# Lookup parts moved from the first batch's scan to behind the second scan

## What was changed

The five parts counted in the first batch's 16 steps are counted at "last" instead, which then has nine. The total at the end of "last" is 93 before and after. The total at the start of the second scan falls from 79 to 74, and at its end from 89 to 84.

```diff
 ROUTER_PARTS = (4, 0)
 F_PARTS = [3, 3, 6]
 SCAN_PARTS = (2, 0, 4, 0)
-N_PARTS = ([0, 1, 0, 1, 1, 0, 0, 0, 0, 1, 0, 1, 0, 0, 0, 0],
+N_PARTS = ([0] * SS,
            [0, 0, 0, 1, 1, 1, 1, 1, 1, 1, 1, 1, 0, 1, 0, 0])
-LAST_PARTS = 4
+LAST_PARTS = 9
 GATE_PARTS = 4
```

## The computation

```python
    def step(x, t):                       # selective scan, 256 steps, 512 channels, 16 states
        a_t, b_t, c_t, u_t = t
        x = a_t * x + b_t * u_t[..., None]
        y = jnp.einsum('bn,bhn->bh', c_t, x) + D * u_t
        return (x, y)
...
    def _ghost_linear(x, idx, lut):
        w = lut[idx]
        return jnp.einsum('bsh,oh->bso', x, w)
    gate = _ghost_linear(x, gate_idx, lut)      # 1376 x 512
    up = _ghost_linear(x, up_idx, lut)
    h = jax.nn.silu(gate) * up
    return _ghost_linear(h, down_idx, lut)
```

## Baseline

| | |
|---|---|
| time, median of 3 (lowest, highest) | 491.2 us (491.11, 491.67) |
| profiled execution: its time, span of its slowest core | 487.93 us, 486.2 us |
| busy, share of the span: PE, VectorE (DVE), ScalarE (ACT), GpSimd (POOL) | 74%, 87%, 62%, 40% |
| COPY_PREDICATED of 128x1024 and narrower (L203) | 68 into lu_leaf, mean 1384 ns; 51 into lu_w, mean 1283 ns |
| granted TensorE clock, 300 to 320 us / 380 to 390 us / 400 to 470 us | 0.50 / 0.66 / 1.00 |
| VectorE busy, 320 to 390 us / 400 to 410 us | 9.1 to 9.9 us of each 10 / 6.76 us of 10 |

### Profiler output for the unedited kernel

One profiled execution on the slowest core, in us unless ns is written; L12 is line 12 of the kernel. 1 busy time (PEld: TensorE's weight loads), 2 busy tenths in 40 slices (PEclk: granted clock), 3 DMA queues, 4 the chain that ended last, 5 costly groups with the idle time before them and its releaser, 6 DMA issues.

```text
span 486.2 us, 5573 instructions; the slowest of 8 cores (480.6 to 486.2 us)
## 1 busy us (share of the span) xinstructions
PE 358.9 (74%) x1880; PEld 258.9 (53%) x1880; DVE 420.6 (87%) x583; ACT 303.6 (62%) x421; POOL 192.2 (40%) x152
## 2 busy tenths in 40 slices
PE   0006778598699698898783755468988489998997
PEld 0006778573664463434363634466877378885442
DVE  3999998888598888687999999999999977999972
ACT  1126987699199256456795856455666617999830
POOL 4899920401003101101299867697668710000000
PEclk9999879589899899799957585575999789999999
DMA  6910000549010107611100001000000101120002
GB/s 138 250 51 1 1 1 1 152 148 326 24 44 0 43 1 231 213 44 30 32 0 2 1 0 44 0 1 1 1 1 1 43 1 28 33 70 22 0 1 86
DMA packets 8476, 25.18 MB, mean 52 GB/s; under 512 B 2688, under 2 KB 3328, under 8 KB 6912
## 3 DMA queue, kind: packets, MB, share of 16 engines
q1 hardware_dynamic: 8448, 24.82, 17.7%
HBM read 23.77 MB, written 1.05 MB: 51 GB/s over the span
## 4 chain that ended last, share of the span: by engine, by line
PE 23%; DVE 16%; issue 10%; POOL 3%; ACT 3%; POOLq 0%; DVEq 0%; ACTq 0%
PE PS L1837 10%; DVE sc_states L1626 8%; PE PS L1849 8%; POOL sc_states L1401 2%; PE PS L1817 2%; DVE lu_w L203 1%; DVE sc_states L1635 1%; DVE lu_leaf L203 1%; PE PS L618 1%; ACT PS L1483 1%; POOL sc_states L1393 1%; DVE sc_xn L645 1%; DVE sc_dt L1600 1%; PE PS L1783 0%; DVE sc_th L1665 0%
## 5 line engine op out<-in xcount | busy, mean ns | idle before, releaser
L190 ACT ACTIVATE lu_leaf<-lu_word,lu_lut,lu_step 128x1024 f32<-128x1024 uint8 (+2 forms) x119 | 138.5, 1197 | 32.5 <-DVE lu_leaf L203 15.5
L1393 POOL TENSOR_TENSOR sc_states<-sc_du,sc_bs 128x1024 f32<-128x1024 f32 x31 | 77.6, 2510 | 38.9 <-ACT sc_bs L1464 23.0
L203 DVE COPY_PREDICATED lu_leaf<-lu_word,lu_leaf 128x1024 f32<-128x1024 uint8 (+2 forms) x68 | 91.7, 1384 | 1.5 <-ACT lu_leaf L190 1.4
L1626 DVE TENSOR_TENSOR_SCAN sc_states<-PS,sc_states 128x512 f32<-128x512 f32 x64 | 74.4, 1207 | 2.4 <-ACT PS L1483 2.4
L1483 ACT ACTIVATE PS<-sc_dt,sc_A 128x256 f32<-128x256 f32 x128 | 54.7, 467 | 30.1 <-DVE sc_states L1626 28.3
L598 PE MATMUL PS<-s_QB,lu_w 128*32 128x64 f32 x512 | 34.4, 239 | 46.5 <-ACT s_QB L428 36.0
L1817 PE MATMUL PS<-ident,sc_states 128*128 128x128 f32 x256 | 48.2, 352 | 27.4 <-POOL sc_states L1401 27.4
L203 DVE COPY_PREDICATED lu_w<-lu_word,lu_leaf 128x1024 f32<-128x1024 uint8 (+2 forms) x51 | 65.3, 1283 | 2.3 <-ACT lu_w L190 0.9
L1817 PEld LDWEIGHTS PS<-ident,sc_states 128*128 128x128 f32 x256 | 41.6, 186 | 32.8 <-POOL sc_states L1401 31.8
L598 PEld LDWEIGHTS PS<-s_QB,lu_w 128*32 128x32 f32 x512 | 33.9, 124 | 46.8 <-POOL lu_w L309 36.0
L1401 POOL TENSOR_TENSOR sc_states<-sc_states,sc_cs 128x1024 f32<-128x1024 f32 x16 | 40.3, 2517 | 5.1 <-DVE sc_states L1626 4.7
(11 more groups left out here) (235 smaller groups left out, 624.3 us busy)
## 6 DMA issues: line engine op xcount, KB each, us to landing
lu_word<-in_idx SPq DMA_DIRECT2D x15, 512.0 KB, 3.8
home<-in_W SPq DMA_DIRECT2D x6, 1024.0 KB, 11.3
home<-in_w_attn SPq DMA_DIRECT2D x4, 1024.0 KB, 13.1
w<-in_W SPq DMA_DIRECT2D x2, 1024.0 KB, 15.3
out_h<-h SPq DMA_DIRECT2D x4, 256.0 KB, 2.1
ff_b<-in_b SPq DMA_DIRECT2D x2, 256.0 KB, 3.8
lu_word<-in_idx SPq DMA_DIRECT2D x1, 384.0 KB, 3.2
s_xc<-in_xc SPq DMA_DIRECT2D x1, 256.0 KB, 4.4
```

The lines of the kernel that those rows point to most:

```text
L190: eng.activation(out, self.bit(c, 0), ACT.Identity, bias=self.lut[:, 2 * j:2 * j + 1], scale=self.step16[:, j:j + 1]).then_inc(self.leaf_r, 1)
L203: eng.copy_predicated(part(to), self.bit(c, bit + 1), part(src)).then_inc(self.merged, 1)
L1393: eng.tensor_tensor(bu[:, m % RING], du[:, p], bs[:, m % RING, :].unsqueeze(1).broadcast_to([P, KB, SEQ]), ALU.mult).then_inc(bu_s, 1)
L1626: eng.tensor_tensor_scan(x, a[:, half, :], x, 0.0, ALU.mult, ALU.add).then_inc(scan_s, 1)
```

## Measured

The kernel needs nearly the same time, 0.5% more.

The kernel became slightly slower: the ratio of its times to those of the kernel before is 1.005, with a 95% interval of 1.0027 to 1.0074, which is 1.3 to 3.6 us of 491.2 us; the middle is 2.5 us. The median of all 22 runs is 491.8 us, and 491.3 us for the kernel before beside it. The ratio goes by fast runs alone; in slow ones some cores go at a lower clock, and as later batches have many of them, of the kernel before too, the experiments are read by the lengths of stages and by the spans of cores whose mean granted clock was 0.86 or more.

What follows compares the result with a forecast made beforehand. The prediction took VectorE as close to the bound in the first scan and TensorE as setting the end in the tail. Its terms, -5.2 + 0.7 + 5.1 + 0.7 = +1.3 us, gave 492.5 us, range 489.0 to 496.0 us.

Steps and rivals of the forecast that it cites:

- The first scan, -5.2 us foretold: First scan, VectorE close to the bound: five merges of 8.1 us together leave, of which 5.2 us are saved.
- a loop over the other engines: First scan: GpSimd over TensorE to ScalarE, for which VectorE still waited 0.25 us behind the first merge.
- The first merge: First of the five merges in the first scan, 1.38 us long: its removal probably saves nothing.
- the few tenths per merge: First scan: each merge but the first loses a few tenths of its saving to waits for ScalarE.
- The second scan, +0.7 us foretold: Second scan: it gains one merge on VectorE, eight and a mask where it had seven and a mask, for 0.7 us.
- the price of half a merge: Second scan: the added merge counted at about half its length, since another step loses one; 0.7 us.
- TensorE standing still, 5.1 us foretold: Behind the second scan: block 9 needs chunk 9 whole, so TensorE waits for nearly all of four merges, 5.1 us.
- The clock, 0.7 us foretold as a guess: Behind the second scan: TensorE's pause may cost clock besides, 0.7 us.
- The prediction's way to a faster kernel: First scan gives back all 8.1 us, tail costs 5.1, second scan 0.7: 488.9 us; chance of faster 0.25.

## Review

### Why the prediction had the direction right and half of the size

**The cause of the outcome.** Five merges (COPY_PREDICATED on VectorE, which put the looked-up weights together) left the first scan, which gave back 6.0 us, and four of them came to the stretch behind the second scan, which became 8.1 us longer; the second scan itself gained one merge and 0.6 us. The sum, +2.7 us of stages, less 0.2 us by which the first scan began earlier, is the +2.5 us of the result. Of the 8.1 us, 5.6 us are the later start of block 9 on TensorE, the first block that needs the late weights, and 2.4 us are that block's own lengthening at the low clock.

**The first scan, -5.2 us foretold, -6.0 us measured (5.3 us on the slowest core).** The size held, and the reason for it only in part. The prediction put all that would not come back of the 8.1 us down to VectorE's waits for ScalarE, through a loop over the other engines. The first merge was called free by that loop, and it was: the scan behind it began at the same point of the stage, with a wait of 1.50 us for ScalarE in place of 0.25 us. But in sum the waits of this scan's scan instructions for ScalarE fell, from 2.1 to 1.0 us in the mean of the cores. What kept the rest is that other instructions of VectorE came to stand beside a multiplication on GpSimd: a normalisation and a subtraction became 2.0 us longer each, and another instruction 1.3 us shorter. In the mean of the cores 7.9 us of merges went (what overlaps the instruction before is not counted), 0.9 us of waits went, and 2.8 us of these instructions came, which makes the 6.0 us. That this came out near the few tenths per merge that were taken off is luck.

**The second scan, +0.7 us foretold, +0.6 us measured, but not for the reason given.** It is not the price of half a merge. In the mean of the cores the eight merges of after take 12.9 us together where the seven of before took 14.2 us, and the mask of the index words, which stands with them, 0.55 us in place of 1.8 us, since less of them fell beside multiplications on GpSimd (on the slowest cores the three longest merges were 2.7, 3.4 and 3.0 us before, 2.3 us the longest after). Three waits for ScalarE of 1.0 to 1.2 us, where there had been one of 0.8 us, took the place of that time; on the slowest cores the scan was even 0.7 us shorter. With the first scan's five merges made in the second scan instead, its length rose by 12.6 us: a merge there costs from 1.3 to 3.5 us by where it falls. The Trainium skill, page "SBUF — State Buffer", section "SBUF: two separate sides", calls the port pair that VectorE and GpSimd share an exclusive lock: of a GpSimd instruction that reads SBUF and a VectorE instruction with two inputs in SBUF, the later one fully blocks. The trace agrees, with 3.45 us for a merge behind a multiplication of 2.53 us and 1.29 us without one.

**TensorE standing still, 5.1 us foretold, 5.6 us measured.** The step held: block 9 started when its fourth merge was done, 5.69 us after the last transpose on the slowest core. On four of the cores the start, counted from the end of the second scan, was 5.1 us later than in the kernel before, as foretold. On the four others block 8, the block ahead of the merges, still ran at a granted clock of 0.50 for most of its time and took 5.5 to 5.6 us, so that the merges behind its gating, and block 9 with them, came 1.05 us later still; in the mean that is the other 0.5 us.

**The clock, 0.7 us foretold as a guess, 2.4 us measured.** That a pause may cost clock was rightly foreseen, but its price came from no row, and this is the term that was mis-sized. It was 1.7 us too small, the first scan's gain 0.8 us too small to the other side, and so the sum came out at +1.3 us in place of +2.5 us. While TensorE stood for 5.7 us, the granted clock fell to 0.50, and it stayed there for about 5 us after the products had begun, so that nearly all of block 9 ran at 1.2 GHz: 6.37 us for sixteen products that took 3.62 us before. With six matmuls in the gap whose product is not used, and nothing else altered, the clock stayed at 1.00, the block took 3.69 us, and the stretch behind the scan lost 2.1 to 2.7 us of its length on like cores. The Trainium skill, page "TensorE: Matmul & The Clock Gate", section "What's actually happening", has the throttled state as the default, which activity releases; this trace agrees, with 0.50 behind the pause and 1.00 behind the products.

**What the prediction left out.** It took TensorE as what bounds the stretch behind the scan, and the merges as a delay to it. They also delay VectorE and ScalarE, whose stream of merges and of leaves (the pieces that ScalarE makes for the merges) runs along with the products until near the end, and in which VectorE also gates each finished block. With the block that needs the late weights put one place later, TensorE's stand fell from 5.7 to 1.6 us, and only 2 to 4 us of the 8.1 us came back: on the best cores the stretch behind the second scan was 96.8 us, 3.9 us over the kernel before, and TensorE waited 3.06 us for the gating of the last blocks in place of 1.27 us. On two cores the block now in its place took 1.7 us longer at the low clock, and the end did not move. So there are two paths: TensorE's, with the stand and the low clock, sets the end of the changed kernel, and behind it lies the stream's, which is late by 3.9 us and is left when the first is shortened. In the stream VectorE waits 2.96 us for ScalarE, which has leaves to make before the tanh of that block, and is busy from there on; how the 3.9 us divide between VectorE's merges and ScalarE's leaves was not measured apart.

**The other side.** The prediction's way to a faster kernel, 488.9 us, would have needed all 8.1 us of the first scan's merges back and nothing lost by the clock; 6.0 us came back, and the clock took 2.4 us.

### What to carry to other kernels

Before work moves from a busy stage to a later one, ask for each of its results who consumes it next: the four merges were needed by the second block of products behind the scan and cost their whole length there, while the stage they came from gave back 6.0 of its 8.1 us of merges. Price a stand of TensorE with the restart: here the restart at half clock was nearly half as dear as the stand. When instructions leave an engine, look at what those that stay will run beside: here two of them came to stand behind GpSimd. And when an idle time is taken away, follow the other engines to the end, since the same move can have delayed a second path too: here about half of the loss was left on it.

### What the runs showed of the hardware

- In some executions of one chip the granted clock of the gated net stood at 0.81, neither 0.50 nor 1.00, on most cores: sixteen products took 4.38 us, 3.62 us at 1.00, and the kernel before took 512.7 us in the median there. In stretches of 1 us:

```profile
424.00:425.00 1.00, 1.00 (x6) 0.81 0.00 0
425.00:426.00 1.00, 1.00 (x5) 0.81 0.00 0
```

The Trainium skill, page "TensorE: Matmul & The Clock Gate", section "Seeing it yourself", tells of a peak-current limiter that takes a die to 13/16 of the clock, 81.2%, when several of its cores run dense matmuls. The measured 0.81 agrees in its value. Its reach differs in one execution here: cores 4 and 5 had 0.81 in the gated net, and cores 6 and 7 of the same die 1.00. The kernel before ran this stretch at 1.00 on all its cores in its own profile, and what decides between them is open.

- A merge that began behind a multiplication on GpSimd took up to 3.54 us, and 1.29 us alone. A subtraction of 32x256 on VectorE took 2.44 us behind one and 0.42 us alone, and half of a normalisation, 128x512, 2.58 and 0.54 us.
- A wait of TensorE of 2.0 us near the end was followed by a granted clock of 0.50 on six cores of one execution, where the next sixteen products took 5.35 us, and by 1.00 on the two others, where they took 3.67 us.
